# A sampling stage on eight cores: the first four of seven tiles finish their offsets ahead of the rest

## The chip, the cores and the metric

The kernel runs on the eight cores of one Trainium2 chip. Four images are computed, two cores an image: both cores of a pair compute the shared parts of their image, and each owns one half of its rows. The metric is the device time of the slowest core, in microseconds (us).

## What is computed

Two residual blocks follow one another on x of shape (4, 384, 56, 56). Only the first is touched. It samples a value image at learned positions and attends to the samples:

```python
value = _dwconv(x, w_v, b_v, 1)
query = _dwconv(x, w_q, b_q, 1).reshape(Bx * NH, HC, -1)
key = _dwconv(x, w_k, b_k, STRIDE).reshape(Bx * NH, HC, -1)
off = _dwconv(x, w_off1, b_off1, STRIDE)
o = jnp.transpose(off, (0, 2, 3, 1))
o = (o - mu) / jnp.sqrt(var + 1e-05) * ln_g + ln_b
o = jax.nn.gelu(o, approximate=False)
offset = jnp.einsum('bhwc,pc->bhwp', o, w_off2)
pos = jnp.tanh(offset + ref)
v_sampled = _grid_sample_bilinear(value, pos[..., ::-1])
attn = jnp.einsum('bcm,bcn->bmn', query, key) * SCALE
out = jnp.einsum('bmn,bcn->bcm', attn, v_sampled)
y = jnp.einsum('bchw,oc->bohw', out.reshape(Bx, Cx, Hx, Wx), w_out)
```

Here x is normalised over 32 groups of channels first, mu and var are the mean and the variance of o over its channels, and y is added to x. There are 28x28 = 784 sampled positions. The sampling takes, for each position, the four neighbouring pixels of the value image and adds them with bilinear weights. As no softmax stands between them, keys and samples can be multiplied first: a small matrix of 384x128 entries takes the place of the attention.

## The kernel before

**Convolutions (lines 595 to 627).** 32 groups of 12 channels are convolved as matmuls, turned so that positions lie on partitions, and copied by VectorE into VKO, which holds the value image (four parity slots), the keys and the offsets (slot VS_+1). The 784 positions are KT = 7 tiles of 112. SyncE stores the values to a scratch image in DRAM, pair_scr, in three chunks of channels (store_values, line 399); the last chunk's sixteen stores are issued after the last group (line 420), all on SyncE's queue. Queries are stored by SyncE too.

**Offsets.** This is the part that is edited. VectorE takes the statistics of all seven tiles (lines 1308 to 1357), GpSimd the reciprocal roots in two calls (line 499, groups of 4 and 3 tiles, GT). VectorE normalises the tiles of a group but its last, which ScalarE does (last_normed). TensorE transposes them back, for each of the two groups and each k of three blocks of 128 channels (offsets_back, lines 631 to 642), into three banks of PSUM used in turn. ScalarE applies the Gelu (line 1027). Then TensorE multiplies with w_off2 (offset_dots, line 649) for group 0 and group 1, each matmul two records in the profile, into one bank. VectorE waits for both, adds the reference points (OFF, line 1373), ScalarE takes the tanh, and VectorE computes in a chain of small steps the floor of the position, the index IX and the bilinear weights W4 (lines 1379 to 1402). All of that is done once for all seven tiles.

**Gathers.** GpSimd waits for all stores (pair_st) and for the index (ixi), and then issues fourteen indirect DMAs, two image rows for each tile (line 506). They land in G, which lies over VKO's values.

**Corners.** For tile t ScalarE scales the first corner (left_corners, line 1049) and VectorE adds the others into VSM (add_corners). Tiles 0 to 3 have one sample row: VectorE adds three corners and TensorE multiplies VSM with the keys in three matmuls (key_value, line 658). Tiles 4 to 6 (ROWS_FROM = 4) have two: the upper and the lower image row are kept apart, ScalarE scales one corner of each, VectorE adds one to each, and TensorE multiplies both rows, six matmuls. Each matmul is two records.

**Behind them.** The product, bank 7, is masked (MT, line 1431), multiplied with w_out (line 667), split into a high and a low part (W2TH, W2TL), and then the output projection of eight strips runs in three passes of matmuls (lines 573 to 575, project_first, project_strip). The strips of x that it is added to are loaded by SyncE once the last VSM is made (vs_s, line 429), into the space of G.

**What sets the order.** Each engine's program is written out by hand and waits on semaphores. Between the Gelus and the corners ScalarE copies two weights (WQH, WPH) and VectorE splits them (WQL, WPL).

## Time and profile before

| What | Value |
|---|---|
| Median of 3 runs (lowest to highest) | 576.21 us (576.1 to 576.49) |
| The profiled execution | 576.12 us |
| Its span on the slowest core, core 1 | 574.3 us |
| Spans of the eight cores | 566.5 to 574.3 us |
| PE (matmul) busy | 520.3 us, 91% |
| DVE, ACT, POOL busy | 306.7, 232.9, 167.9 us |
| Chain that ended last, by engine | PE 75%, DVE 17%, POOL 3%, DMA 3% |
| Gathers G<-pair_scr | 14, median 5.7 us from issue to landing |

The page of the profile belongs to the slowest core. PE is TensorE, PEld its weight loads, DVE is VectorE, ACT is ScalarE, POOL is GpSimd, and SPq and ACTq are the sequencers of SyncE and ScalarE as they issue DMAs. A timeline row gives the start in us, the time that the row covers in us, the engine, the line, the operation, what it writes and reads, and how many instructions were merged. PEclk is TensorE's granted clock, 1.00 for 2.4 GHz and 0.50 for 1.2 GHz. Matmuls are pipelined, so a row's length is more than the step from one matmul to the next.

### The profile page before, as it was taken

The numbers are of one execution on the slowest core, as the hardware profiler recorded it, in microseconds if no ns is written. First come the engines' busy times: TensorE is split into PE (matmuls) and PEld (weight loads), VectorE is DVE, ScalarE is ACT, GpSimd is POOL, SyncE is SP. The second block draws the span as 40 slices with busy tenths as digits, with TensorE's granted clock in tenths as the row PEclk, the third lists the DMA queues.
The fourth block names the chain that finished last, engine by engine and source line by source line (L and its number), as shares of the span: only waits on it lengthen the run. The fifth ranks groups of instructions, "written<-read, shape, count | busy, mean of one in ns | idle before, by whom it ended". The sixth has DMA issues, their size and how long they took to land.

```text
span 574.3 us, 7498 instructions; the slowest of 8 cores (566.5 to 574.3 us)
## 1 busy us (share of the span) xinstructions
PE 520.3 (91%) x2873; PEld 463.6 (81%) x2873; DVE 306.7 (53%) x658; ACT 232.9 (41%) x395; POOL 167.9 (29%) x90
## 2 busy tenths in 40 slices
PE   4698999997627998699999999999999999999996
PEld 2354665654517998699999999999999999999996
DVE  3846798864434577225544545645833483247113
ACT  1122433433514230177666555444434443543431
POOL 0322122200074453034554643333320332033000
PEclk9576999999655999699999999999999999999999
DMA  8835688755676951311100030010011001100101
GB/s 201 169 67 125 126 171 193 154 104 121 170 207 163 312 237 35 131 43 42 41 1 1 0 92 1 1 42 2 1 42 44 1 1 42 43 1 1 43 2 42
DMA packets 26346, 46.16 MB, mean 80 GB/s; under 512 B 6958, under 2 KB 21894, under 8 KB 25286
## 3 DMA queue, kind: packets, MB, share of 16 engines
q1 hardware_dynamic: 24575, 40.70, 27.4%
q0 software_dynamic: 1120, 4.82, 3.3%
q8 instruction: 23, 0.38, 0.3%
q10 hardware_dynamic: 615, 0.15, 0.2%
q14 instruction: 13, 0.11, 0.1%
HBM read 31.16 MB, written 9.68 MB: 71 GB/s over the span
## 4 chain that ended last, share of the span: by engine, by line
PE 75%; DVE 17%; POOL 3%; DMA 3%; issue 2%; ACT 0%; SPq 0%; DVEq 0%; ACTq 0%; POOLq 0%
PE bank L573 12%; PE bank L575 12%; PE bank L574 12%; PE bank L599 8%; PE bank L732 5%; PE bank L733 5%; PE bank L734 5%; DVE xbst L1253 4%; PE bank L752 4%; PE bank L850 2%; DVE VKO L1305 2%; PE bank L658 2%; DMA XS<-in_xs 2%; PE bank L837 1%; DVE xnm L1297 1%
## 5 line engine op out<-in xcount | busy, mean ns | idle before, releaser
L599 PE MATMUL bank<-XS,DW 96*120 96x392 f32 x256 | 104.0, 560 | 0.8 <-DVE XS L1286 0.7
L599 PEld LDWEIGHTS bank<-XS,DW 96*120 96x120 f32 x256 | 50.9, 208 | 38.3 <-issue 12.5
L1009 ACT ACTIVATE AQ<-bank,bias,scale 120x392 f32<-120x392 f32 x64 | 43.1, 678 | 91.1 <-PE bank L599 69.0
L1160 ACT ACTIVATE S<-bank,b 128x392 f32<-128x392 f32 x48 | 28.1, 585 | 82.3 <-PE bank L575 82.3
L530 POOL TENSOR_TENSOR rk<-kn,nhalf 128x16 f32<-128x16 f32 (+3 forms) x16 | 46.0, 2887 | 52.7 <-DVE kn L1497 52.7
L1615 DVE TENSOR_TENSOR SL<-S,SH 128x392 fp32r<-128x392 f32 x48 | 26.8, 562 | 57.4 <-ACT SH L1163 57.4
L732 PE MATMUL bank<-WKVH,XH 128*128 128x384 f32 (+1 forms) x150 | 51.7, 345 | 3.7 <-DVE XL L1491 3.7
L573 PE MATMUL bank<-SH,W2H 128*128 128x392 f32 x144 | 50.9, 353 | 0.7 <-DVE SL L1615 0.7
L733 PE MATMUL bank<-WKVL,XH 128*128 128x384 f32 (+1 forms) x150 | 50.7, 338 | 0.0
L734 PE MATMUL bank<-WKVH,XL 128*128 128x384 f32 (+1 forms) x150 | 50.7, 338 | 0.0
L573 PE MATMUL bank<-XRH,W1H 128*128 128x392 f32 x144 | 49.3, 342 | 0.0
L575 PE MATMUL bank<-SH,W2L 128*128 128x392 f32 x144 | 49.1, 341 | 0.0
L574 PE MATMUL bank<-SL,W2H 128*128 128x392 f32 x144 | 49.1, 341 | 0.0
L575 PE MATMUL bank<-XRH,W1L 128*128 128x392 f32 x144 | 49.0, 340 | 0.0
L574 PE MATMUL bank<-XRL,W1H 128*128 128x392 f32 x144 | 48.9, 339 | 0.0
L544 POOL TENSOR_TENSOR rq<-qn,nhalf 98x32 f32<-98x32 f32 x4 | 22.5, 5618 | 48.4 <-DVE qn L1586 48.4
L1253 DVE BATCH_NORM_STATS2 xbst<-XS 96x6 f32<-96x406 f32 x64 | 31.7, 563 | 8.3 <-DMA XS<-in_xs 8.3
L493 POOL TENSOR_TENSOR scale<-xvar,nhalf 120x4 f32<-120x4 f32 (+2 forms) x9 | 8.5, 940 | 93.2 <-DVE xvar L1292 93.2
L548 POOL TENSOR_TENSOR ro<-on,nhalf 98x32 f32<-98x32 f32 x4 | 21.7, 5426 | 36.4 <-DVE on L1606 36.4
L732 PEld LDWEIGHTS bank<-WKVH,XH 128*128 128x128 f32 (+1 forms) x150 | 28.4, 189 | 3.8 <-DVE XL L1491 3.8
L516 POOL TENSOR_TENSOR QL<-QF,CH 128x1176 fp32r<-128x1176 f32 x8 | 23.0, 2876 | 23.0 <-ACT CH L1058 23.0
L658 PE MATMUL bank<-VKO,VSM 112*128 112x128 f32 x60 | 13.9, 415 | 16.8 <-issue 15.7
(181 smaller groups left out, 1142.2 us busy)
## 6 DMA issues: line engine op xcount, KB each, us to landing
XS<-in_xs SPq DMA_DIRECT2D x7, 1218.0 KB, 8.9
X<-in_xt SPq DMA_DIRECT2D x8, 588.0 KB, 13.1
QF<-AQ SPq DMA_DIRECT2D x30, 147.0 KB
pair_scr<-VKO SPq DMA_DIRECT2D x32, 101.1 KB
V<-v_scr SPq DMA_DIRECT2D x4, 588.0 KB
fc2w<-in_fc_w SPq DMA_DIRECT2D x1, 2304.0 KB, 16.6
fc1w<-in_fc_w SPq DMA_DIRECT2D x1, 2304.0 KB, 8.6
out<-X SPq DMA_DIRECT2D x3, 588.0 KB, 3.1
```

Of the source, the lines that this page charges most:

```text
L530: pool.tensor_tensor(rk[0:size, lo:hi], kn[0:size, lo:hi], nhalf[0:size, lo:hi], ALU.pow).then_inc(s["k_rs"], 1)
L573: mm(o, wh, xh, start=first, stop=False)
L574: mm(o, wh, xl, start=False, stop=False)
L575: return mm(o, wl, xh, start=False, stop=stop)
L599: last = mm(bank[(2 * g + h) % 3][0:MO, 0:CT].rearrange("p (r w) -> p r w", w=WK), DW[:, 2 * g + dx, :], xs[:, h * HALF:(h + 1) * HALF, dx ...
L732: mm(p, xh, WKVH[:, k, c0:c0 + C], start=(k == 0), stop=False)
L733: mm(p, xh, WKVL[:, k, c0:c0 + C], start=False, stop=False)
L734: last = mm(p, xl, WKVH[:, k, c0:c0 + C], start=False, stop=(k == KC - 1))
L1009: fn(AQ[g % AQ_SLOTS][:, h * CT:(h + 1) * CT], bank[(2 * g + h) % 3][0:MO, 0:CT], ACT.Identity, bias=bias0[:, g:g + 1], scale=scale0[:, g: ...
L1160: fn(S[:, j % 2, :], bank[j % 2][:, 0:T], ACT.Silu, bias=b1[:, j:j + 1]).then_inc(s["s_s"], 1)
L1253: last = dve.bn_stats(xbst[:, g, h, :], XS[:, b % XSLOTS, g, h * (XF // 2):(h + 1) * (XF // 2)])
L1615: tt(SL[:, j % 3, :], S[:, j % 2, :], f(SH[:, j % 3, :]), ALU.subtract).then_inc(s["sl"], 1)
```

## The change

Five edits go together. (1) The statistics, normalisation, offsets, tanh, index and weights are computed for tiles 0 to 3 first and then for tiles 4 to 6, and the gathers of tiles 0 to 3 wait for the first half of the index alone. (2) The transposes of a group go tile by tile into three banks of their own, so that no group waits for a bank; the Gelus wait for the group's last transpose. The two groups' dots have a bank each. (3) The floor is made in one step, by shifting half a pixel ahead of the conversion to an integer, and the index takes four VectorE steps from the tanh on; the weights follow it. (4) Of the last sixteen value stores ScalarE issues four (the last row, SR-1), SyncE twelve. (5) ROWS_FROM is KT, so that every tile has one sample row.

```diff
@@ -59,7 +59,7 @@
...
 GT_AT = (0, GT[0], KT)
 VB_ = 3
-ROWS_FROM = 4
+ROWS_FROM = KT
 HC0 = 32
 NH1, HD = 8, 48
...
@@ -351,11 +352,13 @@
...
             return slice(t * T, (t + 1) * T)
+        POINTS = 6
         FRONT_CONSTS, FOLD_CONSTS, CONSTS = 5, 2, 10
         NSTEP = 11
         STATS_AT, MEAN_AT, VAR_AT = 4, 7, 8
         W2B = (3, 4, 0)
-        BACK = (7, 3, 5)
+        BACK, DOTS = ((7, 3, 5), (0, 1, 2)), (6, 4)
+        BACK_ORDER = ((0, 1, 3, 2), (0, 2, 1))
         PAIR_ALL = len(VCH) * SR * VS_ * 16
         def q_rows(g):
...
@@ -417,7 +420,7 @@
...
                     if 0 <= half < 2 * SR:
                         store_values(i, (half // 2,), (half % 2,))
-            store_values(len(VCH) - 1, range(SR))
+            store_values(len(VCH) - 1, range(SR - 1))
             sp.dma_start(woT[:, :, :], d["w_outT"]).then_inc(s["wo_ld"], 16)
...
@@ -493,15 +496,16 @@
...
                 if b + 1 < NB:
                     lay_weights(b + 1)
-            pool.wait_ge(s["orv_s"], 1)
             for g in range(len(GT)):
                 part = slice(GT_AT[g], GT_AT[g + 1])
+                pool.wait_ge(s["orv_s"], g + 1)
                 pool.tensor_tensor(ors[:, part], ove[:, part], nhalf[0:TK, part], ALU.pow).then_inc(s["orr_s"], 1)
             pool.wait_ge(s["pair_st"], PAIR_ALL)
-            pool.wait_ge(s["ixi"], 1)
-            alone(pool)
             for t in range(KT):
+                if t in GT_AT:
+                    pool.wait_ge(s["ixi"], GT_AT.index(t) + 1)
+                    alone(pool)
                 for r in range(2):
                     pool.indirect_dma_start(
...
@@ -628,25 +632,26 @@
...
-            def offsets_back(g, k):
-                i = g * KC + k
-                pe.wait_ge(s["vko_ev"], GROUPS)
-                pe.wait_ge(s["ln_s"], g + 1)
-                pe.wait_ge(s["ln_last"], g + 1)
-                after(pe, "gelu", i - len(BACK) + 1)
-                for u in range(GT[g]):
-                    t = g * GT[0] + u
-                    last = tr(bank[BACK[i % len(BACK)]][:, u * TK:(u + 1) * TK], VKO[:, VS_ + 1, t, k * P:(k + 1) * P],
-                              ident[0:TK, 0:TK])
+            def offsets_back(g):
+                after(pe, "vko_ev", GROUPS if g == 0 else 0)
+                for u in BACK_ORDER[g]:
+                    t = GT_AT[g] + u
+                    if u == GT[g] - 1:
+                        pe.wait_ge(s["ln_last"], g + 1)
+                    else:
+                        pe.wait_ge(s["ln_s"], t - g + 1)
+                    for k in range(KC):
+                        last = tr(bank[BACK[g][k]][:, u * TK:(u + 1) * TK], VKO[:, VS_ + 1, t, k * P:(k + 1) * P],
+                                  ident[0:TK, 0:TK])
                 last.then_inc(s["gtp"], 1)
...
                 pe.wait_ge(s["gelu"], (g + 1) * KC)
                 for u in range(GT[g]):
-                    t = g * GT[0] + u
+                    t = GT_AT[g] + u
                     for k in range(KC):
-                        last = mm(bank[6][0:TK, 2 * t:2 * t + 2], GE[:, k, t * TK:(t + 1) * TK], woff2c[:, k, :],
+                        last = mm(bank[DOTS[g]][0:TK, 2 * u:2 * u + 2], GE[:, k, t * TK:(t + 1) * TK], woff2c[:, k, :],
                                   start=(k == 0), stop=(k == KC - 1))
                 last.then_inc(s["dots"], 1)
...
@@ -1009,6 +1013,12 @@
...
                        bias=bias0[:, g:g + 1], scale=scale0[:, g:g + 1]).then_inc(s["cv_ev"], 1)
+            act.wait_ge(s["vko_ev"], GROUPS)
+            lo, hi = VCH[-1]
+            for a in range(2):
+                for b in range(2):
+                    act.dma_start(pair_v[a, b, SR - 1][:, :, lo * CG:hi * CG],
+                                  VKO[(SR - 1) * WK:SR * WK, 2 * a + b, :, lo * CG:hi * CG]).then_inc(s["pair_st"], 16)
             act.wait_ge(s["const_ld"], CONSTS * 16)
             act.wait_ge(s["turned"], GROUPS)
...
@@ -1022,9 +1032,8 @@
...
             def offsets_gelu(g, k):
-                i = g * KC + k
-                act.wait_ge(s["gtp"], i + 1)
-                fn(GE[:, k, GT_AT[g] * TK:GT_AT[g + 1] * TK], bank[BACK[i % len(BACK)]][:, 0:GT[g] * TK], ACT.Gelu,
+                act.wait_ge(s["gtp"], g + 1)
+                fn(GE[:, k, GT_AT[g] * TK:GT_AT[g + 1] * TK], bank[BACK[g][k]][:, 0:GT[g] * TK], ACT.Gelu,
                    bias=ogb[:, k, 1:2], scale=ogb[:, k, 0:1]).then_inc(s["gelu"], 1)
...
@@ -1033,16 +1042,18 @@
...
             for k in range(KC):
                 offsets_gelu(1, k)
+            for g in range(len(GT)):
+                part = slice(GT_AT[g], GT_AT[g + 1])
+                act.wait_ge(s["offr"], g + 1)
+                fn(TH[:, part, :], OFF[:, part, :], ACT.Tanh).then_inc(s["tanh_s"], 1)
             act.wait_ge(s["qw_ld"], 16)
             fn(WQH[:, :, :], qw[:, :, :], ACT.Copy).then_inc(s["wq_h"], 1)
-            act.wait_ge(s["offr"], 1)
-            fn(POS[:, :, :], OFF[:, :, :], ACT.Tanh).then_inc(s["tanh_s"], 1)
             act.wait_ge(s["proj_ld"], 16)
             fn(WPH[:, :, :], projw[:, :, :], ACT.Copy).then_inc(s["wp_h"], 1)
...
             def left_corners(t):
-                act.wait_ge(s["w4s"], 1)
+                act.wait_ge(s["w4s"], 1 if t < GT[0] else 2)
                 after(act, "mt_mm", t - VB_ + 1)
                 act.wait_ge(s[f"gath{t}"], 32)
...
@@ -1305,10 +1316,10 @@
...
                    bank[3 + g % 2][0:TK, 0:KT * TURN].rearrange("p (t o c) -> p t o c", t=KT, c=CG)).then_inc(s["vko_ev"], 1)
-            def offset_stats(i):
+            def offset_stats(i, tiles=range(KT)):
                 dve.wait_ge(s["vko_ev"], OCUT[i + 1] // CG)
-                for t in range(KT):
+                for t in tiles:
                     last = dve.bn_stats(obn[:, t, i, :], VKO[:, VS_ + 1, t, OCUT[i]:OCUT[i + 1]])
                 last.then_inc(s["obn_s"], 1)
...
@@ -1346,15 +1357,15 @@
...
                     offset_stats(OCUT.index((g - 1) * CG) - 1)
             take_turned(GROUPS - 1)
-            offset_stats(len(OCUT) - 2)
-            dve.wait_ge(s["obn_s"], len(OCUT) - 1)
-            for t in range(KT):
-                last = dve.bn_aggr(oag[:, t, :], obn[:, t, :, :].rearrange("p a c -> p (a c)"))
-            last.then_inc(s["oag_s"], 1)
-            dve.wait_ge(s["oag_s"], 1)
-            ts_(ove[:, :], oag[:, :, 1], EPS_LN, None, ALU.add).then_inc(s["orv_s"], 1)
+            for g in range(len(GT)):
+                part = slice(GT_AT[g], GT_AT[g + 1])
+                offset_stats(len(OCUT) - 2, range(part.start, part.stop))
+                dve.wait_ge(s["obn_s"], len(OCUT) - 1 + g)
+                for t in range(part.start, part.stop):
+                    last = dve.bn_aggr(oag[:, t, :], obn[:, t, :, :].rearrange("p a c -> p (a c)"))
+                last.then_inc(s["oag_s"], 1)
+                dve.wait_ge(s["oag_s"], g + 1)
+                ts_(ove[:, part], oag[:, part, 1], EPS_LN, None, ALU.add).then_inc(s["orv_s"], 1)
             for g in range(len(GT)):
                 part = slice(GT_AT[g], GT_AT[g + 1])
...
@@ -1362,44 +1373,39 @@
...
                 for t in range(part.start, part.stop - 1):
                     o = VKO[:, VS_ + 1, t, :]
-                    last = ts_(o, o, ors[:, t:t + 1], onb[:, t:t + 1], ALU.mult, ALU.add)
-                last.then_inc(s["ln_s"], 1)
+                    ts_(o, o, ors[:, t:t + 1], onb[:, t:t + 1], ALU.mult, ALU.add).then_inc(s["ln_s"], 1)
+            def point(g, i):
+                dve.wait_ge(s["point"], g * POINTS + i)
+            for g in range(len(GT)):
+                part = slice(GT_AT[g], GT_AT[g + 1])
+                dve.wait_ge(s["dots"], g + 1)
+                tt(OFF[:, part, :], bank[DOTS[g]][0:TK, 0:2 * GT[g]].rearrange("p (t a) -> p t a", a=2), refp[:, part, :],
+                   ALU.add).then_inc(s["offr"], 1)
+                dve.wait_ge(s["tanh_s"], g + 1)
+                ts_(FI[:, part, :], TH[:, part, :], 1.0 - 1.0 / (W - 1), 0.5 * (W - 1), ALU.add, ALU.mult).then_inc(s["point"], 1)
+                point(g, 1)
+                ts_(FF[:, part, :], FI[:, part, :], 0.0, float(W - 2), ALU.max, ALU.min).then_inc(s["point"], 1)
+                point(g, 2)
+                ts_(IXF[:, 0, part], FF[:, part, 0], float(W * C), None, ALU.mult)
+                ts_(IXF[:, 1, part], FF[:, part, 0], 1.0, float(W * C), ALU.add, ALU.mult).then_inc(s["point"], 1)
+                point(g, 3)
+                stt(IX[:, :, part], FF[:, part, 1].unsqueeze(1).to_broadcast([TK, 2, GT[g]]), float(C), IXF[:, :, part],
+                    ALU.mult, ALU.add).then_inc(s["ixi"], 1)
+                ts_(POS[:, part, :], TH[:, part, :], 1.0, 0.5 * (W - 1), ALU.add, ALU.mult).then_inc(s["point"], 1)
+                point(g, 4)
+                tt(WG[:, part, :], POS[:, part, :], FF[:, part, :], ALU.subtract).then_inc(s["point"], 1)
+                point(g, 5)
+                ts_(WN[:, part, :], WG[:, part, :], -1.0, 1.0, ALU.mult, ALU.add).then_inc(s["point"], 1)
+                point(g, 6)
+                for c, (wy, wx_) in enumerate(((WN, WN), (WN, WG), (WG, WN), (WG, WG))):
+                    last = tt(W4[:, part, c], wy[:, part, 0], wx_[:, part, 1], ALU.mult)
+                last.then_inc(s["w4s"], 1)
             dve.wait_ge(s["wq_h"], 1)
             tt(WQL[:, :, :], qw[:, :, :], f(WQH[:, :, :]), ALU.subtract)
-            dve.wait_ge(s["dots"], len(GT))
-            tt(OFF[:, :, :], bank[6][0:TK, 0:2 * KT].rearrange("p (t a) -> p t a", a=2), refp[:, :, :], ALU.add).then_inc(s["offr"], 1)
-            def point(i):
-                dve.wait_ge(s["point"], i)
-            dve.wait_ge(s["tanh_s"], 1)
-            ts_(POS[:, :, :], POS[:, :, :], 1.0, 0.5 * (W - 1), ALU.add, ALU.mult).then_inc(s["point"], 1)
-            point(1)
-            cp(FI[:, :, :], POS[:, :, :]).then_inc(s["point"], 1)
-            point(2)
-            cp(FF[:, :, :], FI[:, :, :]).then_inc(s["point"], 1)
-            point(3)
-            tt(FG[:, :, :], FF[:, :, :], POS[:, :, :], ALU.is_gt).then_inc(s["point"], 1)
-            point(4)
-            tt(FF[:, :, :], FF[:, :, :], FG[:, :, :], ALU.subtract).then_inc(s["point"], 1)
-            point(5)
-            ts_(FF[:, :, :], FF[:, :, :], 0.0, float(W - 2), ALU.max, ALU.min).then_inc(s["point"], 1)
-            point(6)
-            tt(WG[:, :, :], POS[:, :, :], FF[:, :, :], ALU.subtract)
-            ts_(IXF[:, 0, :], FF[:, :, 0], float(W * C), None, ALU.mult).then_inc(s["point"], 1)
-            point(7)
-            stt(IXF[:, 0, :], FF[:, :, 1], float(C), IXF[:, 0, :], ALU.mult, ALU.add)
-            ts_(WN[:, :, :], WG[:, :, :], -1.0, 1.0, ALU.mult, ALU.add).then_inc(s["point"], 1)
-            point(8)
-            ts_(IXF[:, 1, :], IXF[:, 0, :], float(W * C), None, ALU.add).then_inc(s["point"], 1)
-            for c, (wy, wx_) in enumerate(((WN, WN), (WN, WG), (WG, WN), (WG, WG))):
-                last = tt(W4[:, :, c], wy[:, :, 0], wx_[:, :, 1], ALU.mult)
-            last.then_inc(s["w4s"], 1)
-            point(9)
-            cp(IX[:, :, :], IXF[:, :, :]).then_inc(s["ixi"], 1)
             def add_corners(t):
...
@@ -1411,6 +1417,7 @@
...
                 else:
                     dve.wait_ge(s["vs_c0"], done + 1)
+                    dve.wait_ge(s["w4s"], 1 if t < GT[0] else 2)
                     for c in range(1, 4):
                         if c > 1:
...
```

The statistics on VectorE, at the end of the convolutions. Rows of before, then of the change; obn holds partial statistics, oag the moments, ove the variance with epsilon, onb the shift:

```order
L1312 BN_STATS obn<-VKO 112x6 x7
L1354 BN_AGGR oag<-obn 112x2 x7
L1357 TENSOR_SCALAR ove<-oag 112x7
L1361 SCALAR_TENSOR_TENSOR onb<-oag,ors 112x4
L1365 TENSOR_SCALAR VKO<-VKO,ors,onb 112x384 x3
```

```order
L1323 BN_STATS obn<-VKO 112x6 x4
L1365 BN_AGGR oag<-obn 112x2 x4
L1368 TENSOR_SCALAR ove<-oag 112x4
L1323 BN_STATS obn<-VKO 112x6 x3
L1365 BN_AGGR oag<-obn 112x2 x3
L1368 TENSOR_SCALAR ove<-oag 112x3
L1372 SCALAR_TENSOR_TENSOR onb<-oag,ors 112x4
L1376 TENSOR_SCALAR VKO<-VKO,ors,onb 112x384 x3
```

The variance of four tiles is ready ahead of the statistics of the last three, which move behind it.

The index on VectorE, between the offset dots and the corners. Before, the index IX stands ten rows further on, behind the four rows of W4:

```order
L1369 TENSOR_TENSOR WQL<-qw,WQH 128x1152
L1373 TENSOR_TENSOR OFF<-bank,refp_s 112x14
L1379 TENSOR_SCALAR POS<-POS 112x14
L1381 CAST FI<-POS 112x14
L1383 CAST FF<-FI 112x14
L1385 TENSOR_TENSOR FG<-FF,POS 112x14
L1387 TENSOR_TENSOR FF<-FF,FG 112x14
L1389 TENSOR_SCALAR FF<-FF 112x14
```

```order
L1386 TENSOR_TENSOR OFF<-bank,refp_s 112x8
L1389 TENSOR_SCALAR FI<-TH 112x8
L1391 TENSOR_SCALAR FF<-FI 112x8
L1393 TENSOR_SCALAR IXF<-FF 112x4
L1394 TENSOR_SCALAR IXF<-FF 112x4
L1396 SCALAR_TENSOR_TENSOR IX<-FF,IXF 112x2x4
L1398 TENSOR_SCALAR POS<-TH 112x8
```

The index of four tiles now stands five rows behind OFF, the position and the weights stand behind it, and the weight split WQL has moved behind both groups.

ScalarE, from the last convolution output to the corners:

```order
L1009 ACTIVATE AQ<-bank,bias_109,scale_108 120x392 x64
L1022 ACTIVATE VKO<-VKO,onb,ors 112x384 x2
L1027 ACTIVATE GE<-bank,ogb 128x448 x3
L1027 ACTIVATE GE<-bank,ogb 128x336 x3
L1037 ACTIVATE WQH<-qw 128x1152
L1039 ACTIVATE POS<-OFF 112x14
L1041 ACTIVATE WPH<-projw 128x1152
L1049 ACTIVATE VSM<-G,W_90 112x384 x10
```

```order
L1013 ACTIVATE AQ<-bank,bias_109,scale_108 120x392 x64
L1020 DMA pair_scr<-VKO 28x7x120 x4
L1032 ACTIVATE VKO<-VKO,onb,ors 112x384 x2
L1036 ACTIVATE GE<-bank,ogb 128x448 x3
L1036 ACTIVATE GE<-bank,ogb 128x336 x3
L1048 ACTIVATE TH<-OFF 112x8
L1048 ACTIVATE TH<-OFF 112x6
L1050 ACTIVATE WQH<-qw 128x1152
L1052 ACTIVATE WPH<-projw 128x1152
L1060 ACTIVATE VSM<-G,W_90 112x384 x7
```

Four stores stand ahead of the normalisation, both tanhs ahead of the weight copies, and the corners are seven instead of ten.

## Rows read from the trace of the kernel before

**Rows 1.** Cores view: span and mean granted clock of the slowest core.

```profile
core 1: 574.3 us, clock 0.932
```

**Rows 2.** Timeline of core 1, from the last stores to the first gather.

```profile
140.88 7.90 SPq L405 DMA_DIRECT2D pair_scr<-VKO  x16
140.89 0.78 DVE L1312 BATCH_NORM_STATS2 obn<-VKO 112x6 f32<-112x36 f32 x7
141.70 0.99 DVE L1354 BATCH_NORM_AGGREGATE oag<-obn 112x2 f32<-112x24 f32 x7
...
144.22 1.26 DVE L1365 TENSOR_SCALAR VKO<-VKO,ors,onb 112x384 f32<-112x384 f32 x3
...
145.58 4.18 PE L640 MATMUL bank<-ident_s,VKO 112*128 112x112 f32 x21 [5.45 <-DVE VKO L1365]
...
146.60 3.83 ACT L1027 ACTIVATE GE<-bank,ogb 128x448 f32<-128x448 f32 x6 [0.31 <-PE bank L640]
...
149.55 4.81 PE L649 MATMUL bank<-woff2c,GE 128*112 128x2 f32 x42
...
151.51 1.36 DVE L1369 TENSOR_TENSOR WQL<-qw,WQH 128x1152 fp32r<-128x1152 f32 x1 [5.06 <-ACT WQH L1037]
154.39 0.17 DVE L1373 TENSOR_TENSOR OFF<-bank,refp_s 112x14 f32<-112x14 f32 x1 [1.52 <-PE bank L649]
...
155.05 0.17 DVE L1381 CAST FI<-POS 112x14 int32<-112x14 f32 x1
...
157.05 0.16 DVE L1402 CAST IX<-IXF 112x14 int32<-112x14 f32 x1
...
158.13 1.38 POOL L506 DMA_INDIRECT G<-pair_scr,IX  x1 [13.33 <-DVE IX L1402]
```

**Rows 3.** Timeline of core 1: corners and products of the first and the last tiles.

```profile
165.07 0.61 ACT L1049 ACTIVATE VSM<-G,W 112x384 f32<-112x384 f32 x1 [9.21 <-DMA G<-pair_scr,IX]
165.72 1.97 DVE L1417 SCALAR_TENSOR_TENSOR VSM<-G,W,VSM 112x384 f32<-112x384 f32 x3 [7.25 <-ACT VSM L1049]
...
167.74 1.65 PE L658 MATMUL bank<-VKO,VSM 112*128 112x128 f32 x6 [13.39 <-issue]
...
177.79 7.30 PE L658 MATMUL bank<-VKO,VSM 112*128 112x128 f32 x36 [0.31 <-issue]
...
180.83 1.12 ACT L1049 ACTIVATE VSM<-G,W 112x384 f32<-112x384 f32 x2 [1.03 <-PE bank L658]
...
185.12 0.56 DVE L1431 TENSOR_TENSOR MT<-bank,head_s 128x384 f32<-128x384 f32 x1 [2.50 <-PE bank L658]
...
185.83 2.17 PE L667 MATMUL bank<-woT,MT 128*128 128x384 f32 x6 [0.74 <-DVE MT L1431]
```

**Rows 4.** Stretches of core 1: busy by engine; last three columns PEclk, DMA share, GB/s.

```profile
148.00:150.00 2.00, 2.00 (x14) 1.89 (x13) 0.00 (x0) 1.98 (x5) 0.00 (x0) 0.55 0.80 181
...
152.00:154.00 2.00, 2.00 (x19) 2.00 (x19) 0.87 (x1) 0.00 (x0) 0.00 (x0) 0.80 0.85 268
...
180.00:185.00 5.00, 5.00 (x28) 4.78 (x26) 1.62 (x3) 3.27 (x4) 1.89 (x1) 0.61 0.09 9
```

**Rows 5.** Line 649 on core 5: ns min/median/max, first and last start in us.

```profile
L649 PE MATMUL bank<-woff2c,GE x42: 213/326/326, 142.8 to 150.4; 128*112 128x2 f32 x42
```

**Rows 6.** Chain of waits of core 1, start of the keys stage: start, us, what.

```profile
238.58 0.69 PE bank L732
239.27 0.32 PE bank L733
...
242.12 0.18 PE bank L733
```

**Rows 7.** DMA packets of core 1 in 150.0 to 150.5 us, by size.

```profile
DMA packets 41, 0.06 MB, mean 122 GB/s; under 512 B 30, under 2 KB 30, under 8 KB 41
```

**Rows 8.** Loads on ScalarE's queue at the kernel's start: KB, us from issue to landing.

```profile
ident_s<-in_ident ACTq DMA_DIRECT2D x1, 64.0 KB, 14.6
once_s<-in_once ACTq DMA_DIRECT2D x1, 45.0 KB, 4.3
```

More of the change, by code:

```diff
@@ L174, in build @@
         refp, OFF, POS = sb("refp_s", [TK, KT, 2]), sb("OFF", [TK, KT, 2]), sb("POS", [TK, KT, 2])
-        FI, FG, FF = sb("FI", [TK, KT, 2], I32), sb("FG", [TK, KT, 2]), sb("FF", [TK, KT, 2])
+        FI, FF = sb("FI", [TK, KT, 2], I32), sb("FF", [TK, KT, 2])
+        TH = sb("TH", [TK, KT, 2])
         WG, WN, W4 = sb("WG", [TK, KT, 2]), sb("WN", [TK, KT, 2]), sb("W4", [TK, KT, 4])
@@ L180, in build @@
         RB = sb("RB", [P, T], at=[points_at])
-        assert points_at + T * 4 <= top[0]
+        top[0] = max(top[0], points_at + T * 4)
         shared = top[0]
@@ L693, in _ @@
             for g in range(len(GT)):
-                for k in range(KC):
-                    offsets_back(g, k)
+                offsets_back(g)
             pe.wait_ge(s["const_ld"], CONSTS * 16)
```

## Prediction

> **What bounds the kernel now.** I read the cores view first: core 1 is the slowest, and its 574.3 us [rows 1] are the span of the profiled execution, whose own time is 576.12 us, 0.09 under the median of 576.21. All sums below are made on core 1, against 576.12. About 0.2% (1.15 us) is what a measurement of this kernel can tell from no change.
>
> Next the timeline of the stretch that the change touches. It is one long dependency between two full stretches of TensorE: the convolutions are done when the last statistics start at 140.89 [rows 2], the output projection starts behind the W2 matmuls at 188.0 (185.83 and 2.17 [rows 3]), and whatever moves that start moves the end of the kernel, because from there on the chain of waits is projection matmuls one behind another. Inside the stretch the reader should see [rows 2]: statistics, root, three normalised tiles, then 21 transposes from 145.58, six Gelus from 146.60, 42 records for the offset dots from 149.55 to 154.36, the sum OFF at 154.39, and the finished index at 157.21 (157.05 and 0.16). GpSimd's first gather is issued at 158.13. From there the stage keeps the pace of the gathers: ScalarE takes the corners of the first tile at 165.07 and those of the seventh at 180.83 [rows 3], 15.76 us for six steps, 2.63 a tile.
>
> Last the stretches with the granted clock [rows 4]. It has two levels, half (1.2 GHz) and full (2.4 GHz). A mean of 0.55 in 148 to 150 puts a rise near 149.8, 0.80 in 152 to 154 a fall near 153.2, while the dots still run. In 180 to 185 the mean is 0.61, 1.1 us of full clock at the end: it rose near 183.9, after the 36 records of the two-row tiles had run back to back since 177.79 [rows 3]. The six-record tiles before them had not raised it.
>
> **The change, part by part.**
>
> *Earlier tiles 0 to 3.* Statistics and moments of four tiles instead of seven save 3/7 of 0.78 and of 0.99, 0.76 us; the first transpose waits for one normalised tile instead of three (0.42 each), another 0.84. But the first Gelu now waits for twelve transposes instead of four. The 21 take 3.97 to the first dot, 0.19 each [rows 2], so eight more cost 1.5: the Gelus start where they did, at 146.6. Three of them, 4/7 of the six's 3.83, end at 148.8, and the dots of group 0, no longer behind the nine transposes of group 1, start at 148.9: **0.65 gained.**
>
> *24 dot records instead of 42.* At core 1's rate 24/42 of 4.81 is 2.75 us. The rate depends on the clock: on core 5 the 42 take from 142.8 to 150.7, 7.9 us [rows 5]; core 6 reads like core 5, the other six like core 1. At that rate 24 take 4.5. OFF then starts at 151.65 or at 153.4, against 154.39.
>
> *Four index steps.* OFF to the end of the index is 2.82 now. OFF, tanh and the first step take 0.66 to the start of the next [rows 2]; after them FF, the two rows of IXF (0.08 apart) and IX at 0.21 make 1.33. **1.49 gained.** The weights move behind the index and are first used 8 us later.
>
> So the first gather comes 0.65+2.06+1.49 = 4.2 us earlier with dots at core 1's rate, 2.5 with dots at core 5's. I take **3.3**: six of eight cores had the faster rate, but now the transposes end 0.9 us before the first dot, where they used to run into it.
>
> *The last three tiles.* Their dots (18 records, 3.4 us at the slow rate) and index are done by about 158.2; with two gathers a tile the ninth follows the first by four tiles, 10.5 us at the pace above, near 165. Seven microseconds of cover; without it GpSimd would stall there.
>
> *Stores.* SyncE issues twelve last stores instead of sixteen (7.90 us, 0.49 each [rows 2]); ScalarE issues four. At SyncE's rate they hold ScalarE from 140.9 to 142.9, and the tile that it normalises is ready for that at 143.4, so 0.5 us covers them; beyond it that tile would be late, though it is transposed third. I cost the split at nothing: the sixteen stores' small packets already run out in 150.0 to 150.5 [rows 7], before the new index. Past the twelve stores three loads move 2 us forward; nobody waits for them.
>
> *Copies moved behind the tanhs.* Two weights are copied on ScalarE and then split on VectorE, 1.36 us a split [rows 2]. With slow dots the second tanh is done at 157.2; two copies, at no more than that each, and the second split end by 161.3. The first corners come 2.5 to 4.2 earlier than 165.07 [rows 3], with slow dots at 162.6: 1.3 us of cover. Without it the first tile's adds would be late, and the transfers behind them would not.
>
> *One sample row per tile.* Nine matmuls (18 records) go. In the last tile, the matmuls end after 0.65 for the first corner, 1.97 for three adds, 0.05, and 1.65 for six records, and MT starts 0.03 later: 4.35 after the corner, against 180.83 to 185.12, 4.29 [rows 3]. **0.1 lost.** VectorE's 1.97 a tile fits in 2.63.
>
> *What one row does to the clock.* This is the price that the diff doesn't show. With six-record tiles and the gaps between them the clock stayed at half through tiles 0 to 3. Now all seven tiles are such. So the three W2 matmuls (185.83, 2.17 us at full clock [rows 3]) and the first projection matmuls should start at half clock and wait for a rise. How long? Dense work was followed by a rise 6.1 us later here (177.79 to 183.9), and in the keys stage 3.5 us later (238.58 to 242.1, where the step goes from 0.32 to 0.18 [rows 6]). Those steps also give the price: 1-0.18/0.32 = 0.44 us lost for each at half clock. So 1.5 to 2.7; I allow 2.9 for slower W2 matmuls and take **2.1**, the mean of the two rows. Below nothing it can't be: the clock cannot rise above full, where it is now.
>
> Sum: -3.3+0.1+2.1 = -1.1, from 576.12 to **575.0 us**. Its own range: -4.2+0.1+1.5 gives 573.5, -2.5+0.1+2.9 gives 576.6.
>
> **Rivals.**
>
> *Slow dots.* The clock never reaches full for the dots of group 0. For it: cores 5 and 6, and the new gap ahead of the dots. Against: six cores of eight. -2.5+0.1+2.1 gives 575.8. The Trainium skill, "TensorE: Matmul & The Clock Gate", section "Part 4: PE-mode transpose", says that transposes do not count as TensorE activity in the way other matmuls do and do not bring the full clock. By that rule the dots are always slow, and the time is this rival's. The trace disagrees: at 149.8 the clock rose after 4 us of these transposes alone. So the rule adds nothing to this chance, which I take from the cores.
>
> *No loss of clock.* The last tile's records and the W2 matmuls raise it before the projection, or the loss hides behind a transfer. For it: only 0.7 us lie between the two. Against: tiles 0 to 3, which raised nothing. 576.12-3.3+0.1 = 572.9, down to 572.0 with fast dots.
>
> *Slower: the stores on ScalarE's queue land late.* The gather waits for all stores. ScalarE's queue shows one load of 64 KB landing 14.6 us after its issue [rows 8], at the start of the kernel beside SyncE's loads; here it works beside twelve stores. The last of its four is issued near 142.3; 14.6 later is 156.9, the first gather at 157.8, 0.3 earlier than now. The change then does not do what it says, but still pays for the clock: -0.3+0.1+2.1 gives 578.0. It decides from a landing past 153.9, the forecast index. Against it: another load on that queue landed in 4.3 [rows 8]. The Trainium skill, "DMA: Bandwidth & Descriptors", section "Issuing engines are not separate DMA queues", says that transfers issued from several engines interleave on the same 16 DMA engines, and that a second issuer saves only issue time. By that rule the four stores land among the other twelve and the time is the forecast's. No row here shows both queues storing at once, so the rival keeps a chance.
>
> **How the numbers follow.** Forecast 0.52, slow dots 0.24, no loss of clock 0.12, slower by late stores 0.12. Faster by over 0.2% means under 575.06, slower over 577.36. The forecast lies just under that line, so a little over half of its chance is faster (0.29) and the rest the same (0.23); of slow dots 0.05 is faster, 0.17 the same, 0.02 slower with a long clock delay; no loss is faster, late stores slower. Together 0.46 faster, 0.40 same, 0.14 slower. The range runs from 572.4, which takes in most of the case without loss, to 577.4; it leaves out late stores and the far end of fast dots.
>
> **What would show it.** In the new profile the Gelus should start 5.7 us behind the last statistics, as now, and the dots 2.3 us after them; the index should end 2.5 to 4.2 us earlier against those statistics, and GpSimd's first gather be released by the index, not by a store. The spacing of the tiles should stay near 2.6. The granted clock should stay at half until the W2 matmuls or the first projection, whose early steps should be twice as far apart as the later ones. I am wrong in the clock if those steps are short from the start, wrong in the front if the first gather waits for stores, and wrong in the dots if their rate on the slowest core differs from the middle that I took.

## The result, and the profile after

The changed kernel takes 580.92 us (median of 14 executions, 576.47 to 582.8), the kernel before 576.15 beside it (14 executions, 571.98 to 580.16). The ratio, which is what is compared throughout, is 1.0065, with a 95% interval of 1.0043 to 1.0088: slower by 0.65%, some 3.7 us (the two medians alone lie 4.8 us apart), where 575.0 was forecast and 577.4 was the end of the range. The profiled execution took 582.21 us, near the upper end of the fourteen. The cores view, span and mean granted clock, answers to [rows 1]; core 6 is the slowest, and core 1 is read below so that it can be laid beside the rows of before.

```profile
core 1: 575.5 us, clock 0.926
...
core 6: 580.4 us, clock 0.917
```

The timeline of core 1 from the last stores to the first gather answers to [rows 2]. The columns are start, us covered, engine, line, operation, what it writes and reads, count, and the idle time with its releaser.

```profile
137.83 6.18 SPq L408 DMA_DIRECT2D pair_scr<-VKO  x12
137.84 1.96 ACTq L1020 DMA_DIRECT2D pair_scr<-VKO  x4
137.84 0.49 DVE L1323 BATCH_NORM_STATS2 obn<-VKO 112x6 f32<-112x36 f32 x4
...
141.14 4.15 PE L645 MATMUL bank<-ident_s,VKO 112*128 112x112 f32 x21 [4.05 <-DVE VKO L1376]
...
143.65 3.52 ACT L1036 ACTIVATE GE<-bank,ogb 128x448 f32<-128x448 f32 x6 [1.06 <-PE bank L645]
...
145.75 7.97 PE L654 MATMUL bank<-woff2c,GE 128*112 128x2 f32 x42 [0.46 <-ACT GE L1036]
150.40 0.17 DVE L1386 TENSOR_TENSOR OFF<-bank,refp_s 112x8 f32<-112x8 f32 x1 [7.65 <-PE bank L654]
...
151.53 0.17 DVE L1396 SCALAR_TENSOR_TENSOR IX<-FF,IXF 112x8 int32<-112x8 f32 x1
...
152.62 1.17 POOL L510 DMA_INDIRECT G<-pair_scr,IX  x1 [11.19 <-DVE IX L1396]
```

Counted from the start of the last statistics (137.84), the Gelus start at 5.81, the dots at 7.91 and the index at 13.69; on core 1 of before the index came at 16.16 (157.05 less 140.89 [rows 2]). So the front gains 2.5 us here. The first gather waits for the index and for no store. The 42 dots take 7.97 us, and they do so on all eight cores, where six of eight took 4.8 to 4.9 before.

A few microseconds later, on the same core, the gathers of tiles 0 and 1 are issued beside VectorE's two weight remainders:

```profile
155.25 0.94 POOL L510 DMA_INDIRECT G<-pair_scr,IX  x1 [0.27 <-issue]
...
155.99 1.35 DVE L1408 TENSOR_TENSOR WQL<-qw,WQH 128x1152 fp32r<-128x1152 f32 x1
156.46 2.95 POOL L510 DMA_INDIRECT G<-pair_scr,IX  x1 [0.27 <-issue]
157.25 1.35 DVE L1431 TENSOR_TENSOR WPL<-projw,WPH 128x1152 fp32r<-128x1152 f32 x1
```

The reader should see the fourth gather's issue: it is 2.95 us long, the one ahead of it 0.94. It starts while WQL runs and ends about 0.8 us behind WPL. The last tile, core 1 again, answers to [rows 3]:

```profile
176.31 0.61 ACT L1060 ACTIVATE VSM<-G,W 112x384 f32<-112x384 f32 x1 [1.81 <-DMA G<-pair_scr,IX]
...
176.83 2.24 ACT L1069 ACTIVATE CH<-QF 128x1176 fp32r<-128x1176 f32 x2
176.96 4.21 DVE L1424 SCALAR_TENSOR_TENSOR VSM<-G,W,VSM 112x384 f32<-112x384 f32 x3 [0.49 <-ACT VSM L1060]
178.08 5.62 POOL L520 TENSOR_TENSOR QL<-QF,CH 128x1176 fp32r<-128x1176 f32 x2 [5.53 <-ACT CH L1069]
...
182.91 0.56 DVE L1438 TENSOR_TENSOR MT<-bank,head_s 128x384 f32<-128x384 f32 x1 [1.74 <-PE bank L663]
...
183.61 4.18 PE L672 MATMUL bank<-woT,MT 128*128 128x384 f32 x6 [0.74 <-DVE MT L1438]
...
187.02 1.08 PE L577 MATMUL bank<-CH,W2TH 128*128 128x392 f32 x1
```

Three adds take 4.21 us, where the three of a one-row tile took 1.97 [rows 3]. Beside them runs work that used to come later: with its last corner done, ScalarE copies two strips of the query (CH), and GpSimd splits the first one (QL) from 178.08 on. Then W2 takes 4.18 us instead of 2.17 [rows 3]. The chain of waits of core 6 (start, us, what) has the three adds apart; the third is the long one, and the matmuls behind it wait for it:

```profile
180.42 0.63 DVE VSM L1424
...
181.08 0.63 DVE VSM L1424
...
181.73 2.92 DVE VSM L1424
...
184.69 1.66 PE bank L663 x6
```

The stretches of core 1 answer to [rows 4]; the third column from the right is the granted clock. It is at half through the transposes (first row) and the dots (second), through the last tile (third) and through W2 (fourth), where before it had risen to full by 183.9.

```profile
141.00:143.00 2.00, 1.86 (x10) 1.89 (x11) 1.72 (x5) 0.93 (x2) 0.42 (x1) 0.50 0.88 234
149.00:151.00 2.00, 2.00 (x13) 2.00 (x12) 0.32 (x2) 0.21 (x1) 0.00 (x0) 0.50 0.29 120
177.00:182.00 5.00, 1.95 (x9) 1.65 (x9) 4.10 (x3) 2.07 (x2) 3.92 (x2) 0.50 0.00 2
183.00:187.00 4.00, 3.39 (x6) 1.90 (x7) 1.02 (x2) 0.94 (x2) 0.70 (x1) 0.50 1.03 382
```

The eight cores differ, so the stages are compared as means over the eight cores of each profiled execution, read from the timelines. Each mean is of one execution alone. All times are us behind the start of the last statistics; "issues" is from the start of the first to the end of the last of GpSimd's fourteen gather issues, "adds" from the end of the last corner to the end of the last add. The lower rows are the experiments.

| Kernel | index | issues | last corner ends | adds | MT | W2 to projection | projection | ratio to before (95%) |
|---|---|---|---|---|---|---|---|---|
| before | 16.93 | 18.06 | 41.05 | 0.68 | 43.66 | 2.15 | 46.52 | 1 |
| the change | 13.69 | 19.66 | 38.91 | 4.24 | 44.90 | 3.40 | 49.00 | 1.0065 (1.0043 to 1.0088) |
| e1, two rows | 13.70 | 19.77 | 39.34 | 0.68 | 42.00 | 2.15 | 44.86 | 0.9988 (0.9961 to 1.0015) |
| e2, split held | 13.70 | 19.75 | 38.83 | 1.96 | 42.53 | 3.38 | 46.61 | 1.0029 (0.9997 to 1.006) |
| e3, one row alone | 16.17 | 17.87 | 39.49 | 5.08 | 46.31 | 3.34 | 50.36 | 1.0101 (1.0064 to 1.0138) |
| e4, copies late | 13.69 | 17.49 | 36.61 | 5.18 | 43.53 | 3.36 | 47.59 | 1.0046 (1.0013 to 1.0079) |
| e5, e1 and e4 | 13.69 | 17.69 | 37.57 | 0.69 | 41.20 | 2.58 | 44.49 | 0.9955 (0.9918 to 0.9992) |
| e6, e5 and busy | 11.86 | 17.51 | 35.89 | 0.69 | 39.12 | 2.15 | 41.98 | 0.9919 (0.9887 to 0.995) |
| e7, e2 and busy | 13.69 | 19.59 | 38.88 | 2.30 | 42.52 | 2.21 | 45.47 | 0.9994 (0.9962 to 1.0025) |
| e8, stores on one queue | 13.69 | 19.64 | 38.94 | 5.18 | 45.86 | 3.35 | 49.92 | 1.0082 (1.0051 to 1.0112) |
| e9, before, late and busy | 16.84 | 17.82 | 40.70 | 0.69 | 43.75 | 2.31 | 46.76 | 1.0003 (0.9985 to 1.002) |

Each ratio is against the kernel before, measured beside it on the same chip; the kernel before itself took 576.15 us beside the change, 576.34 beside e5 to e8, 576.16 beside e9, and 582.89 beside e1 to e4, which ran on another chip, so times in us are not set side by side across them. Executions in a slower state, in which the cores of a die run at a lower clock and the time is some per cent longer, are left out of the ratios. Intervals of neighbouring ratios overlap; where two runs differ by less than 0.5%, the verdict rests on the stage times.

### The profile page after: what moved, and what is told of

It is laid out like the page before. It is cut to its first block, busy times and chain, and to the rows that moved or that the text cites. A ratio compares the mean times of both kernels' runs of the same rounds, so it can differ in the third digit from the quotient of the medians.

```text
span 580.4 us, 7473 instructions; the slowest of 8 cores (569.5 to 580.4 us)
## 1 busy us (share of the span) xinstructions
PE 526.1 (91%) x2855; PEld 467.6 (81%) x2855; DVE 312.5 (54%) x671; ACT 231.3 (40%) x393; POOL 170.7 (29%) x90
## 4 chain that ended last, share of the span: by engine, by line
PE 73%; DVE 16%; DMA 4%; POOL 4%; issue 2%; ACT 1%; SPq 0%; DVEq 0%; POOLq 0%; ACTq 0%
PE bank L577 12%; PE bank L579 12%; PE bank L578 12%; PE bank L603 8%; PE bank L736 5%; PE bank L737 5%; PE bank L738 5%; DVE xbst L1264 4%; PE bank L756 4%; DMA G<-pair_scr,IX 3%; PE bank L854 2%; DVE VKO L1316 2%; DMA XS<-in_xs 2%; PE bank L841 1%; DVE xnm L1308 1%
## 5 line engine op out<-in xcount | busy, mean ns | idle before, releaser
L737 PEld LDWEIGHTS bank<-WKVL,XH 128*128 128x128 f32 (+1 forms) x150 | 28.8, 192 | 0.0
```

Of the source, the lines that this page charges most:

```text
L737: mm(p, xh, WKVL[:, k, c0:c0 + C], start=False, stop=False)
```

## The experiments

**Theory:** the front gains its 3 us, and three things take back more: GpSimd's query split beside the last adds, gather issues that wait for VectorE's weight remainders, and a clock that stays at half because one sample row leaves TensorE less work. **Rivals:** the early group itself moves TensorE's work out of its stretch of full clock; the long adds and issues come from late transfers.

**e1: two sample rows again.**

```diff
-ROWS_FROM = KT
+ROWS_FROM = 4
```

> The changed kernel with one edit undone: tiles 4 to 6 keep two sample rows. Theory A (the one sample row is what costs): the last tile has one add behind its last corner again, so the last add ends about 0.7 us behind the last corner instead of 4.2, before GpSimd's split starts; TensorE has 12 products a tile at the end again, and W2 runs in about 2.2 us instead of 4.2. Counted from the start of the last statistics, MT at about 42.0 us (44.9 with the change, 43.7 before), the projection at about 44.9 (49.0 and 46.5), and the time near 576.8 us, 4 under the changed kernel and level with before. Rival B (the early group of tiles itself pulls the work out of the stretch of full clock): W2 stays at 4.2 us, the projection starts at about 46.1, 578 us. Rival C (GpSimd's split runs beside the last add whatever the rows): the last add still takes over 2 us, MT near 44, 580 us.

Theory A holds: adds 0.68, MT at 42.00, the projection at 44.86, and a ratio of 0.9988 whose interval holds the 576.8 us that it gave. The last corners of core 1:

```profile
168.73 1.12 ACT L1060 ACTIVATE VSM<-G,W 112x384 f32<-112x384 f32 x2 [0.88 <-DMA G<-pair_scr,IX]
169.38 1.15 DVE L1416 SCALAR_TENSOR_TENSOR VSM<-G,W,VSM 112x384 f32<-112x384 f32 x2 [0.86 <-ACT VSM L1060]
...
171.01 5.32 POOL L520 TENSOR_TENSOR QL<-QF,CH 128x1176 fp32r<-128x1176 f32 x2 [5.77 <-ACT CH L1069]
...
173.42 2.17 PE L672 MATMUL bank<-woT,MT 128*128 128x384 f32 x6 [0.74 <-DVE MT L1438]
```

The split starts after the last add (170.53), since ScalarE has a second corner to scale first, and W2 is back at 2.17 us. Without this one edit the slower kernel is level with before. The early group stands in this run unchanged, so rival B falls, and the short adds rule out rival C.

**e2: the split held back.** One wait, ahead of GpSimd's splits:

```diff
+            pool.wait_ge(s["vs_s"], KT)
+
             def project_low(t):
                 pool.wait_ge(s["ch"], t + 1)
```

> The changed kernel, with GpSimd's first split of the queries held back until the last tile's sum is done. Theory A (the split and VectorE's adds are in each other's way): the last three adds take 1.9 us instead of 4.2, MT comes 2.3 us earlier (42.6 us behind the start of the last statistics), the split ends at about 46.3 and the projection starts at about 46.7, W2 still takes 4.2 us; 578.6 us. Rival B (the adds are long for another reason, such as a late gather): adds at 4.2 us, and the time at 580.9 or above it, since the split comes later.

The adds take 1.96 us and MT comes at 42.53, 2.4 earlier than with the change; W2 to projection stays at 3.38. The line view of the adds shows it shortest (ns min/median/max, first and last start), first for core 6 of the change, then for core 0 of this run:

```profile
L1424 DVE SCALAR_TENSOR_TENSOR VSM<-G,W,VSM x21: 617/619/2905, 163.3 to 181.7; 112x384 f32<-112x384 f32 x21
```

```profile
L1426 DVE SCALAR_TENSOR_TENSOR VSM<-G,W,VSM x21: 617/619/619, 155.7 to 174.7; 112x384 f32<-112x384 f32 x21
```

Of 21 adds one was 2.3 us too long, and none is when the split is kept away. ScalarE's copies of the query (CH) still run beside the last adds in this run, so it is not they that stretch an add (core 0):

```profile
173.26 2.24 ACT L1071 ACTIVATE CH<-QF 128x1176 fp32r<-128x1176 f32 x2
173.38 1.93 DVE L1426 SCALAR_TENSOR_TENSOR VSM<-G,W,VSM 112x384 f32<-112x384 f32 x3 [0.74 <-ACT VSM L1062]
...
175.40 5.29 POOL L522 TENSOR_TENSOR QL<-QF,CH 128x1176 fp32r<-128x1176 f32 x2 [6.33 <-DVE VSM L1426]
```

Both inputs of such an add lie in SBUF, and so do both of the split. The Trainium skill, "SBUF — State Buffer", section "Who interferes with whom", says that a VectorE instruction with two SBUF inputs contends with a GpSimd instruction that reads SBUF, that the ports which they share are an exclusive lock, and that the order of issue decides who waits. The trace agrees: on core 6 of the change two adds take 0.63; the third starts at 181.73, 0.2 us behind a split of 2.7 us, and takes 2.92, until 0.4 us behind that split's end.

**e3: one sample row alone,** in the kernel before.

```diff
-ROWS_FROM = 4
+ROWS_FROM = KT
```

> The kernel before with one edit of the change alone: one sample row for all seven tiles. Theory A: the last three adds take 4.2 us beside GpSimd's split, MT comes at about 46.5 us behind the start of the last statistics (43.7 before), W2 runs at half the clock on all cores (4.2 us), the projection starts at about 50.6 (46.5 before); near 580 us. Rival B (the loss belongs to the early group, the four index steps and the stores): the last adds take 1.9 us, W2 2.2, and the time is that of before within 1 us.

MT at 46.31, the projection at 50.36, ratio 1.0101: theory A, with a somewhat larger loss than forecast. This edit alone costs 1.0%. Its adds come to a mean of 5.08 because on two cores the last one ends 7.2 and 8.0 us behind the last corner.

**e4: the weight remainders moved.** The pairs of lines that make WQL and WPL go behind W2's remainders:

```diff
-            dve.wait_ge(s["wq_h"], 1)
-            tt(WQL[:, :, :], qw[:, :, :], f(WQH[:, :, :]), ALU.subtract)
...
-            dve.wait_ge(s["wp_h"], 1)
-            tt(WPL[:, :, :], projw[:, :, :], f(WPH[:, :, :]), ALU.subtract)
...
+            dve.wait_ge(s["wq_h"], 1)
+            tt(WQL[:, :, :], qw[:, :, :], f(WQH[:, :, :]), ALU.subtract)
+            dve.wait_ge(s["wp_h"], 1)
+            tt(WPL[:, :, :], projw[:, :, :], f(WPH[:, :, :]), ALU.subtract)
             for t in range(STRIPS):
                 project_add(t)
```

> The changed kernel with VectorE's two weight remainders (WQL, WPL) moved from between the index and the first corners to behind W2's remainders, ahead of the projection's first add. Theory A (GpSimd's gather issues wait for these two): the fourth issue takes about 1 us instead of 2.95, the 14 issues take some 17.4 us instead of 19.7, and the last corner and all that follows come 1.9 to 2.3 us earlier; the last adds still take 4.2 us; 578.8 us. Rival B (the fourth issue is long because descriptors or transfers are queued, whatever VectorE does): issues and time as with the change, 580.9 us. If the two land on the projection's way instead, X's first add is late by over 1 us and the gain is that much smaller.

The issues shrink from 19.66 to 17.49 us and the last corner ends 2.3 earlier, at 36.61. The projection starts only 1.4 earlier, since on two cores of this execution the last add ends 8.0 us behind the last corner. The ratio falls by 0.0019, within the intervals of both runs. The third to fifth issue of core 1, and the remainders in their new place:

```profile
149.55 0.94 POOL L510 DMA_INDIRECT G<-pair_scr,IX  x1 [0.27 <-issue]
...
150.75 0.93 POOL L510 DMA_INDIRECT G<-pair_scr,IX  x1 [0.27 <-issue]
151.95 0.93 POOL L510 DMA_INDIRECT G<-pair_scr,IX  x1 [0.27 <-issue]
...
180.43 1.35 DVE L1453 TENSOR_TENSOR WQL<-qw,WQH 128x1152 fp32r<-128x1152 f32 x1
181.69 1.35 DVE L1455 TENSOR_TENSOR WPL<-projw,WPH 128x1152 fp32r<-128x1152 f32 x1
183.25 1.03 DVE L1443 TENSOR_TENSOR X<-X,bank 128x392 f32<-128x392 f32 x2 [0.21 <-PE bank L579]
```

X's first add waits for TensorE and not for them. The section just cited also reports a probe in which a tensor_tensor did not stall descriptor generation, with a reason that it marks as inferred; by that e4 would have changed nothing. Here two of them stretched a gather's issue by 2 us, and the measurement decides. What the issue waits for inside GpSimd no run shows.

**e5: e1 and e4 together.**

> The changed kernel with both: two sample rows for tiles 4 to 6 again, and VectorE's WQL and WPL behind W2's remainders. Theory A (two separate losses that add up): from the run with two rows, the 14 gather issues shrink by some 2.2 us, so the projection starts at about 42.7 us behind the start of the last statistics (44.9 with two rows alone, 49.0 with the change, 46.5 before), and the ratio to before falls by 0.004, to about 0.995. Rival B (with two rows the corners on ScalarE set the pace, not the gathers): the issues shrink and the projection still starts at 44 or later, ratio 0.998.

The ratio is 0.9955, as the two losses add up. The projection came at 44.49 and not at 42.7: on five cores W2 takes 2.2 us and the projection starts at 42.2 to 43.8; on cores 5 to 7 the clock is still at half there, and it starts at 46.6 to 47.1. So even two rows do not always bring the clock in time.

**e6: a busy TensorE ahead of the transposes,** on top of e5.

```diff
+            for _ in range(22):
+                mm(bank[6][:, 0:P], ident[:, :], ident[:, :], start=True, stop=True)
             for g in range(len(GT)):
                 offsets_back(g)
```

> The run before this one in the list, with 22 products of the identity into an unused bank between TensorE's last turn of the convolution and the first transpose of the offsets, where it stands idle for 4 us. Theory A (the dots run at 1.2 GHz because TensorE stood idle there): the clock stays at full level through transposes and dots, the 42 dots take 4.8 us instead of 7.97, the first index comes some 2 to 2.7 us earlier than 13.7 us behind the start of the last statistics, and the ratio falls by 0.004 to 0.990. Rival B (the transposes with their gaps do not hold the clock): dots at 7.97 us, the index at 13.7 or later by what the products hold up, ratio unchanged at 0.995.

The index comes 1.8 us earlier than in e5, at 11.86, and the ratio is 0.9919. The projection starts 2.5 earlier than in e5; 0.4 of that is W2, which takes 2.17 us on all eight cores here, and why it does is open. Half of theory A holds. The products are too many: they last 5.12 us and hold the transposes up by 0.74. And the dots take 6.2 to 6.9 us, not 4.8. Two stretches of core 1:

```profile
136.00:140.00 4.00, 2.72 (x29) 2.54 (x27) 1.12 (x4) 3.07 (x5) 0.00 (x0) 1.00 0.85 207
140.00:145.00 5.00, 5.00 (x37) 5.00 (x36) 1.72 (x13) 1.39 (x4) 0.13 (x1) 0.67 0.73 234
```

The clock is at full while the dots begin at 139.75 and falls while TensorE is busy all the time with their two-column records.

**e7: a busy TensorE between the tiles,** on top of e2: one sample row, and three products of the identity behind each key tile.

```diff
             for t in range(KT):
                 key_value(t)
+                if t >= 1:
+                    for _ in range(3):
+                        mm(bank[1][:, 0:P], ident[:, :], ident[:, :], start=True, stop=True)
```

> The changed kernel with GpSimd's split held back, and three products of the identity into an unused bank behind each key tile from tile 1 on: one sample row, but TensorE about as busy as with two. Theory A (one sample row also took TensorE's work away that lifts its clock in time for W2): W2 takes about 2.2 us instead of 4.2 and the projection starts at about 44.6 us behind the start of the last statistics, 2 earlier than with the split held back alone (46.6); the ratio falls by 0.003 to 1.000. Rival B (the clock is late because the tiles come earlier): W2 stays at 4.2 us and the projection at 46.6, ratio 1.003.

W2 to projection is 2.21 us instead of 3.38, the ratio 0.9994. The projection starts at 45.47, 0.9 later than expected, since on two cores the tile before last was late. The end of the tiles on core 0, with W2 behind:

```profile
182.26 0.94 PE L665 MATMUL bank<-VKO,VSM 112*128 112x128 f32 x6 [0.69 <-DVE VSM L1429]
183.03 0.83 PE L709 MATMUL bank<-ident_s 128*128 128x128 f32 x6
183.94 2.17 PE L674 MATMUL bank<-woT,MT 128*128 128x384 f32 x6
```

So the clock in W2 is a matter of how much TensorE does ahead of it, and one sample row takes that work away.

**e8: the sixteen last stores on SyncE again.** ScalarE's four stores go, and SyncE's last loop covers all rows.

```diff
-            store_values(len(VCH) - 1, range(SR - 1))
+            store_values(len(VCH) - 1, range(SR))
```

> The changed kernel with all 16 last value stores on SyncE, as before. Forecast in the prediction's terms (the split of the stores is worth nothing, as the first gather waits for the index): the first gather still comes 14.8 us behind the start of the last statistics, released by the index, and the ratio is the changed kernel's, 1.0065 within its interval. Rival (the last store on SyncE lands behind the index, or ScalarE's stores hold up its norms): the first gather moves by over 0.3 us either way, and the ratio with it by 0.001.

The first gather comes at 14.78 us, as with the change, and the ratio of 1.0082 lies within its interval. The split of the stores is worth nothing. The adds' mean of 5.18 is that of two cores: on core 7 the last two tiles' six adds and the two splits overlap (first row the line of the adds, second the split).

```profile
180.68 8.46 DVE L1418 SCALAR_TENSOR_TENSOR VSM<-G,W,VSM 112x384 f32<-112x384 f32 x6 [2.89 <-ACT VSM L1054]
...
182.31 5.75 POOL L520 TENSOR_TENSOR QL<-QF,CH 128x1176 fp32r<-128x1176 f32 x2 [7.05 <-ACT CH L1063]
```

**e9: the kernel before, with e4's and e6's edits.** No part of the change is in it.

> The kernel before, without any part of the change, but with the two edits that the faster runs added to it: WQL and WPL behind W2's remainders, and the 22 products of the identity ahead of the offsets' transposes. It tells how much of the 0.8% that the run with both edits and two sample rows is under before belongs to the change's early group and four index steps. Theory A (those still gain their 3 us): the 42 dots run at 4.8 us on all cores, the first index comes at about 15.4 us behind the start of the last statistics (16.9 before, 11.9 in the run that has the change's front), the projection starts at about 44.5 (46.5 before, 42.0 in that run), ratio about 0.996. Rival B (the full clock gives it all): the index at 13 or below, the projection at 42.5, ratio 0.992.

Both were wrong: the index comes at 16.84 us, the projection at 46.76, the ratio is 1.0003. The 42 dots take 6.2 to 6.8 us, since the clock falls under them (six cores of before took 4.8), and without the early group all 42 are waited for. So the two additions give nothing by themselves; what e6 gains over before, it gains only together with the change's front.

## Why the prediction was wrong

It added up -3.3+0.1+2.1, -1.1 us. The means over eight cores give, in the same order, -3.24 for the index, then +1.61 for the stretch from the index to the last corner's start (23.00 to 24.61, the corner of 0.61 or the two of 1.12 taken off), +2.87 from there to MT (3.73 to 6.60), and +1.88 for W2 and the first projection matmuls (MT to projection +1.24, and 0.64 from there to X's first add). Together that is +3.1 us (+2.8 on core 1, on which the prediction was made), which is still the distance at the end of the projection (X's last statistics are taken in at 86.83 before and 89.97 after). It goes to +3.7 at the end of the kernel; no run explains that last 0.6.

- **The front came out at its forecast size by luck.** 3.3 was taken as a middle between fast and slow dots. What came is slow dots on every core, as in the rival of slow dots, against a kernel before in which two cores were slow already. On a core of the fast kind the gain is 2.5, on one of the slow kind 5.5 (19.23 to 13.69). In e3, which has the front of before, all eight cores had fast dots (the index at 16.1 to 16.2); against that execution the gain would have been 2.5. The Gelus 5.8 behind the statistics, the dots 2.1 behind them and a gather released by the index are as forecast. The argument against that rival, that the transposes had raised the clock before [rows 4], failed: after the change 4.15 us of them raise it on no core. What tipped it is open.
- **The step that failed most: the last tile, "0.1 lost".** The adds were priced at 1.97, the row of before's first tile, beside which no split runs [rows 3]. One row a tile also frees ScalarE earlier in the last tile, so the query copies and GpSimd's split start beside the adds. What a ScalarE that is done sooner starts next was not asked. It costs 2.2 us (4.21 less 1.97), shown by e2. The rest of the 2.87 is that the price of before was read on core 1, at 4.29, whose two-row records run at half clock; the mean core took 3.73.
- **"The spacing of the tiles should stay near 2.6": it went to 2.9.** The copies were said to have 1.3 us of cover, and the first tile's adds had it. That the remainders would stretch an issue on GpSimd was not asked, and before gave a small hint of it: its first gather, which starts at 158.13 under the end of WPL (157.12 to 158.47), takes 1.38 [rows 2], and 1.17 in e9, where WPL is moved away. It costs 1.6 to 2.2 us, shown by e4.
- **The clock was foreseen and sized well:** 2.1 forecast, 1.88 measured. Its cause, that six-record tiles do not raise the clock, is shown by e1, e3 and e7.
- **The rival on the slow side was the wrong one.** Late stores on ScalarE's queue do not come up, and e8 shows the split of the stores at nothing. The loss of e3, 1.0% for a single line, had no rival at all.

## What to carry to other kernels

When a change takes work from one engine, follow what that engine does next and which neighbour it starts: here a free ScalarE started GpSimd under VectorE's last adds. Price a moved operation also by what it does to the engine that then works beside it; one long issue or one long add in a row of equal ones (the maximum in the line view) is the sign. Of several edits in one change, run each alone: here one line cost 1.0%, the rest with one move gained 0.45% (e5), and with a busy TensorE 0.8% (e6).

## What the runs showed of the hardware

- A gather's issue on GpSimd takes 0.93 us alone (the first of the fourteen 1.17), 2.95 beside two fp32 tensor_tensors of 1.35 us each, and 0.93 to 1.3 when it starts while a corner's add runs. When the add starts second, the issue stays at 0.93 or 0.94 (18 of 18 in the change).
- Blocking goes by whole instructions: an add of 0.62 us took 2.9 beside one split of 2.7, and on cores where a tile was late the last add ended 7.2 to 8.0 us behind the last corner, beside two.
- TensorE's clock fell under records of two columns although the profile shows TensorE busy throughout (1.00, then a mean of 0.67 in e6).
- In the profiled executions of e1 to e4, which ran on another chip than e5 to e9, TensorE's clock shows a third level, 0.81. It sets in behind the start of the projection, so the stages of the table ahead of that are free of it. Core 1 of e1, projection:

```profile
190.00:200.00 10.00, 10.00 (x52) 10.00 (x51) 5.90 (x12) 4.39 (x3) 4.73 (x2) 0.81 0.78 269
```

The profiled executions of before, of the change and of e5 to e9 show none of it. What brings it is not shown.
